# RWKV block with a mixture of experts on one core: engine orders, x loads before the buffer fills, and the second LayerNorm on ScalarE

### What is the reference?

```python
h = layer_norm(x, g1, b1); hp = shift(h)              # shift: one token back
k, v, r = mix_k(h, hp) @ w_tk, mix_v(h, hp) @ w_tv, sigmoid(mix_r(h, hp) @ w_tr)
y = wkv(time_decay, time_first, k, v)                 # a recurrence over the tokens
x1 = x + r * y
h2 = layer_norm(x1, g2, b2); hp2 = shift(h2)          # the second LayerNorm
kk = square(relu(mix_ck(h2, hp2) @ w_ck))
t = layernorm(x + x1 + sigmoid(mix_cr(h2, hp2) @ w_cr) * (kk @ w_cv))
gates = softmax(t @ wg)                               # 8 experts, the best one per token, 512 tokens each at most
e = gelu(dispatched(t) @ w1 + b1) @ w2 + b2
out = layernorm(t + gate * combined(e))
```

### What was edited?

```diff
 X1_ON = "DPPPPPPP"
-X2_ON = "PPPPPPPP"
+X2_ON = "AAAAAAAA"
 X3_ON = "DDDDDDDD"
...
-    dve="""x2d:0 ln1:0 ln1m:0 ln1:1 n1:0 ln1m:1 ln1:2 m1:0 m2:0 m3:0 n1:1 ln1m:2 s:0 m1:1 ln1:3 m2:1 d1:0 d2:0
-    x2d:1 ln1:4 m3:1 bv:0 aa:0 ln1m:3 df:0 s:1 yq:0 m1:2 yy:0 m2:2 ry:0 m3:2 d1:1 x1:0 d2:1 x1s:0 x1m:0
-    s:2 bv:1 aa:1 ln1m:4 df:1 m1:3 yq:1 m2:3 yy:1 d1:2 ry:1 ck:0 m3:3 d2:2 x1:1 x2d:2 ln1:5 x1s:1 n1:2
-    bv:2 x1m:1 s:3 aa:2 ln1:6 df:2 ln1m:5 n1:3 yq:2 x2d:3 ln1:7 yy:2 n1:4 d1:3 ry:2 m1:4 ln1m:6 x1:2
...
+    dve="""ln1:0 ln1m:0 ln1:1 n1:0 ln1m:1 ln1:2 ln1m:2 ln1:3 m1:0 m2:0 m3:0 x2d:0 ln1m:3 ln1:4 x2d:1 s:0 x2d:2
+    m1:1 m2:1 m3:1 d1:0 ln1:5 ln1m:4 d2:0 m1:2 bv:0 aa:0 df:0 m2:2 yq:0 x2d:3 ln1m:5 m3:2 s:1 yy:0 ry:0
+    s:2 d1:1 x1:0 d2:1 x1s:0 d1:2 x1m:0 ln1:6 bv:1 m1:3 ln1m:6 m2:3 aa:1 d2:2 n1:1 df:1 m3:3 yq:1 ck:0
+    yy:1 bv:2 ry:1 aa:2 n1:2 x1:1 s:3 x1s:1 x1m:1 ln1:7 m1:4 df:2 m2:4 yq:2 d1:3 p2:0 yy:2 ln1m:7 d2:3
...
-    act="""ln1m:0 ln1m:1 m3:0 vmm:0 s:0 rmm:0 d2:0 x2a:0 m3:1 ln1m:2 vmm:1 s:1 x2a:1 x2a:2 rmm:1 m3:2 x3a:0
-    ln1m:3 d2:1 vmm:2 s:2 rmm:2 x1m:0 vmm:3 m3:3 d2:2 x2a:3 x2a:4 rmm:3 kk1:0 ln1m:4 s:3 kk2:0 vmm:4
-    x1m:1 cr:0 x2a:5 x2a:6 m3:4 ln1m:5 d2:3 rmm:4 s:4 kk1:1 ln1m:6 cr:1 x1m:2 kk2:1 vmm:5 m3:5 cr:2
-    x3a:1 d2:4 s:5 x3:0 rmm:5 ln1m:7 x2a:7 kk1:2 x1m:3 r1:0 kk2:2 vmm:6 x3a:2 m3:6 x3a:3 cr:3 d2:5 s:6
-    x1m:4 kk1:3 x3:1 kk2:3 rmm:6 d2:6 r1:1 kk1:4 m3:7 vmm:7 kk2:4 x3a:4 x3:2 cr:4 s:7 x1m:5 x3a:5 rmm:7
-    d2:7 r1:2 kk1:5 kk2:5 cr:5 x3:3 wh:0 wh:1 r1:3 x1m:6 cr:6 x3a:6 x3:4 kk1:6 kk2:6 x1m:7 r1:4 wh:2
-    wh:3 x3:5 wh:4 x3a:7 wh:5 kk1:7 wh:6 r1:5 kk2:7 cr:7 wh:7 x3:6 x3:7 r1:6 r1:7""",
-    pool="""ln1m:0 ln1m:1 ln1m:2 ln1m:3 xx:0 x1m:0 ln1m:4 x1m:1 ln1m:5 xx:1 ln1m:6 x1m:2 zm:0 ln1m:7 xx:2 x1m:3
-    zm:1 xx:3 x1m:4 xx:4 r4:0 zm:2 x1m:5 r4:1 zm:3 x1m:6 xx:5 zm:4 r4:2 x1m:7 zm:5 xx:6 xx:7 r4:3 zm:6
-    r4:4 zm:7 r4:5 r4:6 r4:7""")
+    act="""ln1m:0 ln1m:1 m3:0 vmm:0 s:0 ln1m:2 rmm:0 d2:0 vmm:1 m3:1 m3:2 rmm:1 s:1 ln1m:3 x3a:0 s:2 vmm:2 d2:1
+    x2a:0 rmm:2 x1m:0 d2:2 ln1m:4 m3:3 x3a:1 cr:0 kk1:0 kk2:0 s:3 x2a:1 vmm:3 x1m:1 rmm:3 d2:3 m3:4
+    vmm:4 ln1m:5 kk1:1 rmm:4 cr:1 x3a:2 s:4 ln1m:6 x2a:2 vmm:5 kk2:1 x1m:2 d2:4 x3:0 m3:5 m3:6 cr:2
+    rmm:5 kk1:2 s:5 ln1m:7 s:6 x2a:3 kk2:2 x1m:3 d2:5 vmm:6 r1:0 x2a:4 x3a:3 kk1:3 d2:6 x3:1 x1m:4 cr:3
+    rmm:6 kk2:3 m3:7 kk1:4 r1:1 s:7 kk2:4 d2:7 vmm:7 x2a:5 x3:2 x3a:4 cr:4 x3a:5 x1m:5 r1:2 wh:0 rmm:7
+    kk1:5 x2a:6 x3:3 cr:5 kk2:5 wh:1 x1m:6 wh:2 r1:3 wh:3 x2a:7 kk1:6 x3:4 cr:6 kk2:6 r1:4 x1m:7 x3:5
+    x3a:6 kk1:7 r1:5 kk2:7 wh:4 wh:5 x3a:7 wh:6 cr:7 x3:6 r1:6 x3:7 r1:7 wh:7""",
+    pool="""ln1m:0 ln1m:1 ln1m:2 ln1m:3 ln1m:4 ln1m:5 x1m:0 xx:0 xx:1 x1m:1 ln1m:6 x1m:2 xx:2 zm:0 ln1m:7 x1m:3
+    x1m:4 zm:1 r4:0 xx:3 zm:2 xx:4 xx:5 x1m:5 r4:1 zm:3 x1m:6 r4:2 x1m:7 zm:4 xx:6 xx:7 zm:5 r4:3 r4:4
+    zm:6 r4:5 zm:7 r4:6 r4:7""")
...
@@ -302,12 +302,11 @@
             sp.dma_start(wck_sb[:, :], w_ck).then_inc(s("wc_in"), 16)
             sp.dma_start(wcv_sb[:, :, :], w_cv.rearrange("(f p) c -> p f c", p=P)).then_inc(s("wc_in"), 16)
             sp.dma_start(wg_sb[:, :], wg).then_inc(s("wc_in"), 16)
-            load(2)
+            for c in range(2, NCH):
+                load(c)
             sp.wait_ge(s("fillset"), 2)
             for e in range(E):
                 sp.dma_start(disp_t[e], fill[:, :, :]).then_inc(s("disp_fill"), 16)
-            for c in range(3, NCH):
-                load(c)
             for e in range(E):
                 sp.dma_start(w2_sb[:, e, :, :], w2[e].rearrange("(f p) c -> p f c", p=P)).then_inc(s("we_in"), 16)
```

More of the change, by code:

```diff
@@ L40 @@
 ORDER = dict(
-    dve="""x2d:0 ln1:0 ln1m:0 ln1:1 n1:0 ln1m:1 ln1:2 m1:0 m2:0 m3:0 n1:1 ln1m:2 s:0 m1:1 ln1:3 m2:1 d1:0 d2:0
-    x2d:1 ln1:4 m3:1 bv:0 aa:0 ln1m:3 df:0 s:1 yq:0 m1:2 yy:0 m2:2 ry:0 m3:2 d1:1 x1:0 d2:1 x1s:0 x1m:0
-    s:2 bv:1 aa:1 ln1m:4 df:1 m1:3 yq:1 m2:3 yy:1 d1:2 ry:1 ck:0 m3:3 d2:2 x1:1 x2d:2 ln1:5 x1s:1 n1:2
-    bv:2 x1m:1 s:3 aa:2 ln1:6 df:2 ln1m:5 n1:3 yq:2 x2d:3 ln1:7 yy:2 n1:4 d1:3 ry:2 m1:4 ln1m:6 x1:2
-    ln1m:7 m2:4 d2:3 m3:4 ck:1 x1s:2 p2:0 s:4 x2d:4 x1m:2 bv:3 zz:0 aa:3 zs:0 df:3 zm:0 yq:3 m1:5 x2d:5
@@ L46 @@
[L46 to L61, removed]
@@ new lines @@
+    m1:1 m2:1 m3:1 d1:0 ln1:5 ln1m:4 d2:0 m1:2 bv:0 aa:0 df:0 m2:2 yq:0 x2d:3 ln1m:5 m3:2 s:1 yy:0 ry:0
+    s:2 d1:1 x1:0 d2:1 x1s:0 d1:2 x1m:0 ln1:6 bv:1 m1:3 ln1m:6 m2:3 aa:1 d2:2 n1:1 df:1 m3:3 yq:1 ck:0
+    yy:1 bv:2 ry:1 aa:2 n1:2 x1:1 s:3 x1s:1 x1m:1 ln1:7 m1:4 df:2 m2:4 yq:2 d1:3 p2:0 yy:2 ln1m:7 d2:3
+    ry:2 zz:0 m3:4 ck:1 x1:2 bv:3 aa:3 x1s:2 x1m:2 s:4 df:3 zs:0 zm:0 m1:5 m2:5 yq:3 yy:3 ry:3 d1:4 x3:0
+    x1:3 m3:5 m1:6 d2:4 ck:2 m2:6 x1s:3 bv:4 m3:6 s:5 x1m:3 aa:4 n1:3 s:6 df:4 yq:4 p2:1 x2d:4 yy:4 ry:4
@@ new lines @@
+    zz:1 zs:1 x1:4 d1:5 r0:0 x1s:4 d2:5 x1m:4 d1:6 m1:7 zm:1 r1:0 ck:3 rc:0 ri:0 m2:7 oh:0 p2:2 d2:6
+    r2:0 r3:0 x2d:5 bv:5 zz:2 r4:0 x3:1 m3:7 aa:5 bv:6 aa:6 df:5 ck:4 x2d:6 yq:5 zs:2 df:6 r0:1 yy:5 s:7
+    r1:1 n1:4 yq:6 yy:6 zm:2 n1:5 ry:5 rc:1 ri:1 oh:1 d1:7 d2:7 p2:3 x2d:7 x1:5 r2:1 x1s:5 x1m:5 x3:2
+    zz:3 r3:1 r4:1 bv:7 ry:6 aa:7 zs:3 zm:3 x1:6 r0:2 df:7 ck:5 r1:2 x1s:6 rc:2 ri:2 x1m:6 oh:2 p2:4
+    r2:2 x3:3 r3:2 r4:2 yq:7 wl:0 yy:7 zz:4 ry:7 x1:7 r0:3 x1s:7 r1:3 rc:3 x1m:7 ri:3 zs:4 ck:6 oh:3
@@ new lines @@
+    zm:4 r2:3 x3:4 p2:5 zz:5 zs:5 wl:1 r3:3 zm:5 r4:3 r0:4 n1:6 r1:4 rc:4 wl:2 ri:4 oh:4 ck:7 n1:7 x3:5
+    p2:6 r2:4 r3:4 r4:4 wl:3 zz:6 r0:5 r1:5 rc:5 ri:5 oh:5 r2:5 r3:5 zs:6 r4:5 zm:6 x3:6 wl:4 p2:7 zz:7
+    zs:7 zm:7 r0:6 wl:5 r1:6 rc:6 wl:6 ri:6 oh:6 x3:7 r2:6 r3:6 r4:6 r0:7 r1:7 rc:7 ri:7 oh:7 wl:7 r2:7
+    r3:7 r4:7""",
+    pe="""ln1m:0 kmm:0 vmm:0 ln1m:1 hot:0 kmm:1 rmm:0 ln1m:2 kmm:2 hot:1 vmm:1 hot:2 rmm:1 ln1m:3 hot:3 vmm:2
+    ry:0 kmm:3 hot:4 rmm:2 hot:5 x1m:0 vmm:3 ln1m:4 cr:0 ck:0 ry:1 kk1:0 kmm:4 cv:0 x1m:1 rmm:3 cr:1
@@ new lines @@
+    ln1m:5 ry:2 vmm:4 ck:1 rmm:4 kmm:5 ln1m:6 vmm:5 kk1:1 x1m:2 ry:3 kmm:6 x3:0 rmm:5 cr:2 ck:2 ln1m:7
+    cv:1 kk1:2 lg:0 vmm:6 ry:4 x1m:3 kmm:7 cv:2 oh:0 ck:3 cr:3 x3:1 x1m:4 rmm:6 kk1:3 lg:1 ck:4 cv:3
+    kk1:4 ry:5 oh:1 vmm:7 cv:4 x3:2 cr:4 ry:6 x1m:5 lg:2 rmm:7 ck:5 oh:2 cr:5 x3:3 kk1:5 lg:3 ry:7 x1m:6
+    cv:5 oh:3 ck:6 cr:6 x3:4 kk1:6 lg:4 x1m:7 cv:6 x3:5 oh:4 ck:7 lg:5 kk1:7 oh:5 cr:7 cv:7 x3:6 lg:6
+    hot:6 oh:6 x3:7 lg:7 oh:7 hot:7""",
+    act="""ln1m:0 ln1m:1 m3:0 vmm:0 s:0 ln1m:2 rmm:0 d2:0 vmm:1 m3:1 m3:2 rmm:1 s:1 ln1m:3 x3a:0 s:2 vmm:2 d2:1
```

### What did one profiled run look like?

The page is one execution under the profiler, slowest core; times in us unless marked ns, Lnnn a source line. Parts: engine busy times, 40 slices in busy tenths (PEclk is TensorE's granted clock), DMA queues, the critical chain, the costliest instruction groups (busy, mean ns, idle before and its releaser), DMA issues.

```text
span 271.3 us, 4455 instructions
## 1 busy us (share of the span) xinstructions
PE 229.1 (84%) x1350; PEld 173.9 (64%) x1350; DVE 203.2 (75%) x735; ACT 159.8 (59%) x267; POOL 176.9 (65%) x236
## 2 busy tenths in 40 slices
PE   5888698969999799999979899869899999998000
PEld 5555346639468376778679578865399999987000
DVE  3769979987999979999966597863226777768940
ACT  2186676778999779999932866037464444443000
POOL 5450969699996756778965888577001677777650
PEclk9999979999999999999968999999999999999755
DMA  7999400000000000101481001011694011011010
GB/s 193 255 211 290 107 0 1 1 2 1 0 0 2 0 1 2 39 0 33 138 260 40 2 27 36 16 41 34 178 323 131 22 38 38 32 39 32 30 39 9
DMA packets 26600, 17.94 MB, mean 66 GB/s; under 512 B 2311, under 2 KB 24347, under 8 KB 26576
## 3 DMA queue, kind: packets, MB, share of 16 engines
q1 hardware_dynamic: 24384, 13.97, 20.1%
q0 software_dynamic: 2048, 3.67, 4.0%
q10 hardware_dynamic: 144, 0.02, 0.1%
HBM read 9.76 MB, written 8.45 MB: 67 GB/s over the span
## 4 chain that ended last, share of the span: by engine, by line
PE 42%; POOL 20%; DVE 16%; issue 8%; DMA 5%; SPq 5%; ACT 1%; POOLq 0%; DVEq 0%
PE ps_cv L1134 7%; POOL x2n L384 7%; PE ps_cv L1194 5%; PE ps_cr L1194 4%; POOL rs L366 4%; POOL disp L433 4%; DVE st L651 3%; PE ps_h L1110 3%; SPq L308 3%; DMA x_raw<-in_x_dram 3%; PE ps_tb L1053 3%; PE ps_ta L1053 3%; POOL lnw L365 2%; PE ps_h L1172 2%; PE ps_vr L1058 2%
## 5 line engine op out<-in xcount | busy, mean ns | idle before, releaser
L433 POOL DMA_INDIRECT disp<-rows,sidx x32 | 34.6, 1081 | 12.9 <-issue 8.4
L366 POOL TENSOR_TENSOR rs<-lnw,mhalf 128x4 f32<-128x4 f32 x30 | 33.2, 1108 | 2.5
L1134 PE MATMUL ps_cv<-wcv_sb,kk 128*128 128x128 f32 x256 | 31.9, 286 | 0.0
L1134 PEld LDWEIGHTS ps_cv<-wcv_sb,kk 128*128 128x128 f32 x256 | 31.4, 203 | 0.5 <-issue 0.5
L1110 PE MATMUL ps_h<-cx,wck_sb 128*128 128x512 f32 x64 | 30.6, 600 | 0.0
L365 POOL TENSOR_SCALAR lnw<-mv 128x4 f32<-128x4 f32 x30 | 11.3, 377 | 27.8 <-DVE mv L657 26.4
L636 ACT ACTIVATE kk<-ps_h,vcol 128x512 f32<-128x512 f32 x16 | 11.0, 688 | 25.6 <-PE ps_h L1219 25.4
L384 POOL TENSOR_SCALAR x2n<-x,rs,nmr 128x128 f32<-128x128 f32 x32 | 24.0, 762 | 0.9
L454 POOL DMA_INDIRECT out_dram<-xn,tid x18 | 18.1, 1003 | 8.9 <-DVE xn L1020 5.0
L376 POOL TENSOR_SCALAR nmr<-mv 128x4 f32<-128x4 f32 x15 | 7.5, 497 | 24.1 <-DVE mv L657 24.1
L577 ACT ACTIVATE kk<-ps_h 128x512 f32<-128x512 f32 x32 | 17.9, 590 | 3.1 <-PE ps_h L1110 3.0
(11 more groups left out here) (179 smaller groups left out, 611.9 us busy)
## 6 DMA issues: line engine op xcount, KB each, us to landing
disp<-fill SPq DMA_DIRECT2D x8, 260.0 KB, 6.8
x_raw<-disp SPq DMA_DIRECT2D x8, 260.0 KB, 4.6
x_raw<-in_x_dram SPq DMA_DIRECT2D x8, 256.0 KB, 5.7
w_sb<-in_w_dram SPq DMA_DIRECT2D x8, 256.0 KB, 4.8
out_dram<-rows SPq DMA_DIRECT2D x8, 256.0 KB, 4.6
EF<-in_w_dram SPq DMA_DIRECT2D x4, 256.0 KB, 3.6
AB<-in_w_dram SPq DMA_DIRECT2D x4, 256.0 KB, 5.1
disp<-rows,sidx POOLq DMA_INDIRECT x32, 2.3
```

The source lines that it names most:

```text
L366: last = g.tensor_tensor(dst, w, mhalf[:, 0:w.shape[1]], ALU.pow)
L433: g.indirect_dma_start(out=disp[:, :], out_offset=bass.IndirectOffsetOnAxis(ap=sidx[p][:, j:j + 1], axis=0), in_=rows[:, t0[c] + j, :], in ...
L1134: last = t_.matmul(ps_cv[:, j * C:(j + 1) * C], kk[p][:, f, j * TILE:(j + 1) * TILE], wcv_sb[:, f, :], start=(f == 0), stop=(f == FB - 1))
```

### How fast was the old version?

| | before |
|---|---|
| time, median of 3 (lowest to highest) | 275.6 us (275.33 to 278.92) |
| the profiled execution: its time, its span | 273.08 us, 271.3 us |
| TensorE (PE) busy, share of the span | 229.1 us, 84% |
| VectorE (DVE) busy | 203.2 us, 75% |
| GpSimd (POOL) busy | 176.9 us, 65% |
| ScalarE (ACT) busy | 159.8 us, 59% |
| mean granted clock of TensorE | 0.949 |

### What was predicted before the run?

The prediction took the chunk part's chain of waits, through late x loads and GpSimd's second LayerNorm, as the bound; 275.6 - 4 - 6 + 2 = 267.6 us, stated as 267.5, range 259.5 to 275.5.

### What happened to the run time?

Faster: a run takes 4.6% less time than it did.

| | before | after |
|---|---|---|
| time, median | 275.47 us (4 runs) | 262.56 us (4 runs) |
| ratio, 95% interval | | 0.9535 (0.9486 to 0.9583) |
| the profiled execution: its time, its span | 273.08 us, 271.3 us | 262.94 us, 260.9 us |
| GpSimd busy | 176.9 us | 150.2 us |
| ScalarE busy | 159.8 us | 165.1 us |

12.9 us less by the medians. The two profiled executions differ by 10.1 us, and that lies ahead of the experts: their first transposes start at 194.3 us before and at 183.9 us after. The ratios here compare undisturbed runs with undisturbed runs of the kernel before taken beside them, which averaged 271.8 us beside the first four experiments and 276.8 beside the last two, so they need not equal the quotient of two medians.

What follows compares the result with a forecast made beforehand.

Steps and rivals of the forecast that it cites:

- 4 (loads): Chunk part: with x loads ahead of the fills, 4 of VectorE's 5.1 us of waits for them should go.
- 6 (application): Second LayerNorm: GpSimd's 18.4 us on the chain become about 9 on ScalarE; 6 of the 9 us stand.
- 2 (ScalarE fuller): ScalarE: 12.4 us more work, 5.1 us of table loads saved; net 7.3 us, some 2 us given back.
- the way to the other side: ScalarE's in-order list: applications awaiting GpSimd's root delay Relu, Exp, Tanh; about 284 us; slower by over 2%: 0.09.

Runs made afterwards that it cites:

- the first four experiments: Kernel before: loads alone, 0.999; ScalarE applying in old orders, old loads, 1.097. Changed kernel: application back on GpSimd, 1.011; old loads and fills, 1.008.
- the last two: Changed kernel with GpSimd applying for chunks 0 to 4, 0.9635; kernel before with early loads and ScalarE's application in the old orders, 0.985.

### Why was the prediction right, and where its sum was not?

The kernel takes 262.56 us instead of 275.47, a ratio of 0.9535 (0.9486 to 0.9583). The main cause is that the three parts fit each other: the new orders want x early and GpSimd free, and taking back any one part loses most or all of the gain. With the new orders the kernel took 275.59 us (ratio 1.011) with the application back on GpSimd, and 273.92 us (1.008) with the fills back ahead of the loads: all of the gain. With the early x loads and ScalarE's application in the old orders it took 272.97 us (0.985), so the new orders bring the further two thirds, 10.4 us by the medians and 8.7 by the ratios. The amounts in us below are differences of medians of runs taken on different occasions, and are good to a few us.

The prediction said 267.5 us in a range of 259.5 to 275.5, as 275.6 - 4 (loads) - 6 (application) + 2 (ScalarE fuller). The direction and the range held. The sum added up the parts, and the parts don't add. That it came within 5 us is in part luck: neither the 4 nor the 6 us is what its part is worth, and the sum has no term for what the orders bring.

**The loads, 4 us.** This step failed. It took VectorE's 5.1 us of waiting for x loads in the kernel before and let 4 us of it go. Of these 3.1 us stand ahead of the very first statistics, which no sequence of later loads can mend; after the change 3.9 us are left. With the loads alone moved, the waits fell to 3.3 us and the kernel measured 0.999 of before (0.991 to 1.007). In the new orders the same loads are worth 11.4 us: these have the statistics of chunk 3 ahead of the first scan, and with late loads VectorE waited 10.40 us there. A wait says what a load costs in this order, not what it would cost or allow in another.

**The application, 6 us.** That GpSimd's application lies on the path was right, and the size too small. In the new orders it is worth 275.59 - 262.56 = 13.0 us. The prediction scaled the 18.4 us of the chain by tile times, 762 ns on GpSimd to 387 on ScalarE, and let 6 of the 9 us saved stand. ScalarE's tile took 481 ns: the row it was taken from has one operand per partition, the scale, and this one has a scale and a bias. (The Trainium skill, page "ScalarE: Activation LUTs", section "What ACT_TABLE_LOAD costs", says each such pointer operand adds about 93 ns; the two rows of this trace, 386 and 481 ns, differ by 95.) What made it large is that the price isn't even. With ScalarE applying for the last three chunks alone the kernel took 266.56 us, so 9.0 of the 13.0 us hang on them. With the new orders and the application back on GpSimd, VectorE stood idle 5.71 us there for one reciprocal root, which GpSimd's list has behind two applications and the scatter between them. In the kernel before it is alike: GpSimd, 65% busy over the whole span, has next to no idle time there and scatters, makes roots and applies, one behind the other. GpSimd's timeline (start, us, instruction, count, idle before):

```profile
119.22 4.16 POOL L384 TENSOR_SCALAR x2n<-x,rs,nmr 128x128 f32<-128x128 f32 x4
123.55 1.31 POOL L433 DMA_INDIRECT disp<-rows,sidx  x1 [0.17 <-issue]
...
127.72 1.13 POOL L433 DMA_INDIRECT disp<-rows,sidx  x1 [0.30 <-issue]
...
129.21 1.04 POOL L366 TENSOR_TENSOR rs<-lnw,mhalf 128x4 f32<-128x4 f32 x1
...
131.66 1.01 POOL L366 TENSOR_TENSOR rs<-lnw,mhalf 128x4 f32<-128x4 f32 x1
...
133.11 4.17 POOL L384 TENSOR_SCALAR x2n<-x,rs,nmr 128x128 f32<-128x128 f32 x4
```

From 116.58 to 137.28 us the chain of waits of before runs through GpSimd alone: the application of chunk 6 starts behind that of chunk 5, four scatters and two roots. After the change these stretches have gaps, and GpSimd's share of the whole chain fell from 20% to 2%.

TensorE's clock belongs to this price. In the kernel before, TensorE's timeline (an idle time in brackets) and the stretches around the application of chunk 6 (granted clock third from the right):

```profile
59.65 0.66 PE L1053 MATMUL ps_ta<-ident,x2n 128*128 128x128 f32 x4 [2.14 <-POOL x2n L384]
...
125.74 3.74 PE L1134 MATMUL ps_cv<-wcv_sb,kk 128*128 128x128 f32 x32
...
137.33 0.80 PE L1053 MATMUL ps_ta<-ident,x2n 128*128 128x128 f32 x4 [1.98 <-POOL x2n L384]
...
140.37 5.72 PE L1134 MATMUL ps_cv<-wcv_sb,kk 128*128 128x128 f32 x32
```

```profile
128.00:134.00 6.00, 6.00 (x37) 3.99 (x36) 5.92 (x27) 5.53 (x11) 5.50 (x9) 1.00 0.29 89
134.00:141.00 7.00, 5.03 (x32) 4.79 (x31) 4.66 (x17) 3.07 (x5) 5.72 (x7) 0.76 0.99 311
141.00:148.00 7.00, 7.00 (x53) 6.91 (x52) 4.20 (x21) 1.71 (x4) 3.99 (x4) 0.75 0.15 46
```

TensorE idled 1.98 us for x2n, the granted clock was 0.76 and 0.75 on average, so some of either stretch ran at 1.2 instead of 2.4 GHz, and the same 32 products took 5.72 us where they had taken 3.74. With the three groups of small products between them, 1.72, 1.09 and 0.80 us against 0.96, 0.64 and 0.60 at the full clock, that is 3.4 us more. The changed kernel in its like stretch:

```profile
123.00:130.00 7.00, 6.62 (x36) 3.98 (x34) 6.93 (x32) 4.12 (x9) 5.57 (x8) 1.00 0.97 310
130.00:137.00 7.00, 5.51 (x45) 4.90 (x45) 4.38 (x20) 6.93 (x15) 4.47 (x6) 1.00 0.34 96
```

The clock stays at 1.00. With the application back on GpSimd it fell again, to 0.58 from 150 to 157 us, behind an idle time of TensorE of 5.66 us that came from VectorE's wait of 5.71 us. The Trainium skill says, on the page "TensorE: Matmul & The Clock Gate", section "HAM oscillation — how this bites in real kernels", that a wait in which the engine idles can bring the clock down; the fall behind 5.66 us agrees. The wait of 1.98 us doesn't explain its fall by itself: TensorE had idled 2.14 us for x2n of chunk 1, up to 59.65 us, and the clock stayed at 1.00.

The kernel before has one more such stretch, 0.66 from 34 to 39 us, behind 2.56 us in which TensorE waited for GpSimd's first LayerNorm of chunk 3; the changed kernel was granted 1.00 from 5 to 180 us. With 0.57 from 137 to 145 us the two falls of before make some 10 us at 1.2 GHz, which do the work of 5 us at 2.4, so an estimate of what the clock gave back is at most 5 of the 10.1 us between the two profiled executions. No run kept the clock up with the rest unchanged, so how much it is stays open.

**ScalarE's load, 2 us given back.** The prediction counted 12.4 us of new work, less four table loads. The count of the loads was right: four of 1283 ns went, and ScalarE's busy time rose by 5.3 us (forecast: 7.3). The Trainium skill, page "ScalarE: Activation LUTs", section "What ACT_TABLE_LOAD costs", gives 2.66 us for a switch with its drain; in the trace of the changed kernel a load at 31.31 us starts 20 ns behind the step before it and Ln starts 10 ns behind its end, so 1.28 us is what one costs here. No run shows the 2 us by themselves. That a list which runs in order can make the application dear was named as the way to the other side, at about 284 us (275.6 - 4 + 12.4, with nothing in the sum for the waits that it names), and it is real: in the old orders, with x2a late in ScalarE's list and the old loads, the kernel took 297.93 us, and TensorE's products waited 22.7 us for x2n instead of 7.5.

**The orders.** The step that is missing. The prediction looked at 75 to 125 us, found three engines full and let little be won. That stretch stayed about as full as it was; the gain came for the most part ahead of it and behind it. By 75 us VectorE had done 7.1 us more of its work than before, and in the next 50 us only 1.2 us more. From 25 to 50 us VectorE went from 22.64 to 24.85 us of 25 and TensorE from 20.42 to 24.33, and the scan of the running maximum of the last chunk starts 10.5 us earlier, at 91.08 us. What the traces show moved there is the first LayerNorm: GpSimd applies that of chunk 3 at 20.4 us instead of 30.7 and that of chunk 4 at 25.4 instead of 47.4, so TensorE and the scans have work in hand. GpSimd's timeline, before and after:

```profile
30.68 3.56 POOL L384 TENSOR_SCALAR xn<-x_raw,rs,nmr 128x128 f32<-128x128 f32 x4
```

```profile
20.42 2.70 POOL L383 TENSOR_SCALAR xn<-x_raw,rs,nmr 128x128 f32<-128x128 f32 x4
```

Which of the moved steps does most of it stays open: no list was moved by itself.

### What carries over to other kernels?

In a pipeline of engines that each run a fixed list, the parts of a change can be worth little apart and 13 us together, so take each part back from the whole, and do each alone, before one is called the cause. Judge an engine by the stretch: GpSimd at 65% of the span was the chain of waits for 20 us on end where scatters and applications met. And a wait for a load doesn't tell what the load would be worth in a schedule that wants it sooner.

### What did the runs show of the hardware?

GpSimd's tile time went with what VectorE was doing. In the run with the new orders and the application back on GpSimd, four tiles of x2n took 1.75 us while VectorE stood waiting, and 3.52 and 3.64 us while it worked. Not all work of VectorE does it: in the kernel before four tiles took 1.76 us at 101.68 us, beside a scan for the most part. Single ones took from 445 to 2147 ns there. ScalarE's tiles took 477 to 494 ns throughout. The Trainium skill, page "GPSIMD Engine Reference", section "Key points", says that GpSimd shares its SBUF interfaces with VectorE; that fits, but no run here took VectorE's work away to show that it is the cause.
